# A graph network's edge sort: ranks three spans ahead, the first table inside the sort's loop, edge loads of 112 + 15 + 1 partitions

### What is the reference?

```python
def conv(x, row, col, edge_type, w, W, b):          # three times: z1, z2, z3
    deg = segment_sum(ones, col)                    # in-degree
    dis = where(deg > 0, deg ** -0.5, 0)
    xw = einsum('ni,tio->tno', x, W)                # 4 edge types: the "table"
    out = segment_sum(xw[edge_type, col] * (dis[row] * dis[col] * w)[:, None], row)
    return leaky_relu(out + b, 0.01)
x = layernorm(x + (x + z1 + z2 + z3) / 4)
# then one graph-attention layer (2 heads): softmax over the edges of each
# destination, weighted sum of the source rows, bias, residual, layernorm
```

### What was edited?

The edge arrays are loaded by transfers to 112, 15 and 1 partitions. Degree counts are followed at once by the products that place the bins; the edge values are prepared between them and the sort. In the sort, one-hot, totals, scan, `diag` and ranks run three spans ahead instead of two, and the reduction of `picked` over 50 bins becomes an addition of 24 columns onto 24 others and a reduction over 26. Each span makes one block of the first table: ScalarE copies the block's rows to `node`, TensorE transposes it, ScalarE copies the transpose, TensorE multiplies, and ScalarE scales into `rows` a step later. To free banks, `packed` and the bank of the sums have one buffer instead of two. Not shown: semaphore counts, and the moved lines of the preparation, whose text is unchanged.

```diff
+        node = sb("node", [P, 2, P])
...
-        packed = sb("packed", [P, 2, PARTS * BW], BF16, spans)
+        packed = sb("packed", [P, PARTS * BW], BF16, spans)
...
+        def of_block(q, lag):
+            return q.i is not None or 0 <= q.base + lag < NB
...
-                body = flat[0:1, 0:(P - 1) * COLS].rearrange("o (p c) -> (o p) c", p=P - 1)
-                sp.dma_start(tile[0:P - 1, :], body).then_inc(s_in[name], 16)
+                for low, high in ((0, P - 16), (P - 16, P - 1)):
+                    part = flat[0:1, low * COLS:high * COLS].rearrange("o (p c) -> (o p) c", p=high - low)
+                    sp.dma_start(tile[low:high, :], part).then_inc(s_in[name], 16)
                 sp.dma_start(tile[P - 1:P, 0:LAST_COLS], flat[0:1, (P - 1) * COLS:]).then_inc(s_in[name], 16)
...
             act.wait_ge(s_z[0], 1)
-            table(0)
+            act.wait_ge(s_in["x"], 32)
+            act.wait_ge(s_vals, 1)
             def span_body(q):
+                if q.live(-1):
+                    act.wait_ge(s_sums, q.at(-1, 2, 2))
+                    nc.scalar.copy(packed[:, :], bank[4][:, 0:PARTS * BW]).then_inc(s_packed, 1)
+                if of_block(q, -2):
+                    b = q.at(-2)
+                    act.wait_ge(s_tm, q.at(-2, 1, 1))
+                    if of_block(q, -6):
+                        act.wait_ge(s_tw[q.slot(-2)], q.landed(-6))
+                    nc.scalar.activation(rows[:, q.slot(-2), :], bank[5][:, :], ACT.Copy,
+                                         scale=inv_deg[:, bass.ds(b, 1)]).then_inc(s_tr, 1)
                 if q.live(2):
                     w = q.slot(2) % 2
                     if q.live(0):
@@ -716,10 +733,6 @@
                     nc.scalar.copy(val2[:, w, :, :, :],
                                    spread(vals[:, :, span].rearrange("p v c -> p c v").unsqueeze(3),
                                           [P, SPAN, PARTS, 2])).then_inc(s_val2, 1)
-                if q.live(0):
-                    w = q.slot(0) % 2
...
                 if q.live(-1):
...
+                if of_block(q, -1):
+                    act.wait_ge(s_tT, q.at(-1, 1, 1))
+                    nc.scalar.copy(nodeT[:, q.slot(-1) % 2, :], bank[6][:, P:2 * P]).then_inc(s_tc, 1)
+                if of_block(q, 0):
+                    nc.scalar.copy(node[:, q.slot(0) % 2, :].unsqueeze(1), xs[:, bass.ds(q.at(0), 1), :]
+                                   ).then_inc(s_node, 1)
+            run_steps(act, SORT, 6, 3, span_body)
...
+            count_sources()
+            start_groups()
+            end_blocks()
+            pass_groups()
+            list_tiles()
             pe.wait_ge(s_in["w"], 64)
-            table(0, xs, w_all[:, 0, :])
...
-            pe.wait_ge(s_tr, NB)
...
             def body(q):
-                if q.live(2):
-                    pe.wait_ge(s_keys, q.at(2, 1, 1))
-                    if q.live(1):
-                        pe.wait_ge(s_first, q.at(1, 1, 1))
+                if q.live(3):
+                    pe.wait_ge(s_keys, q.at(3, 1, 1))
+                    if q.live(2):
+                        pe.wait_ge(s_first, q.at(2, 1, 1))
+                    if of_block(q, -2):
+                        pe.wait_ge(s_tc, q.at(-2, 1, 1))
                     for c in range(SPAN):
-                        last = total(c, q.slot(2) % 2, q.slot(2))
+                        last = total(c, q.slot(3) % 2, q.slot(3))
                     last.then_inc(s_total, 1)
                 if q.live(-1):
-                    w = q.slot(-1) % 2
                     pe.wait_ge(s_packed, q.at(-1, 1, 1))
...
+                                                packed[:, n * BW:(n + 1) * BW], scale[:, :],
...
                 if q.live(0):
-                    w = q.slot(0) % 2
-                    if q.live(-2):
-                        pe.wait_ge(s_packed, q.at(-2, 1, 1))
...
                         for n, c in enumerate(range(cs.start, cs.stop)):
-                            last = nc.tensor.matmul(bank[4 + w][:, 0:PARTS * BW], p_hot[:, h, n, :],
+                            last = nc.tensor.matmul(bank[4][:, 0:PARTS * BW], p_hot[:, h, n, :],
...
-                    pe.wait_ge(s_diag, q.at(2, 1, 1))
+                if of_block(q, -1):
+                    if q.live(3):
+                        pe.wait_ge(s_first, q.at(3, 1, 1))
+                    pe.wait_ge(s_node, q.at(-1, 1, 1))
+                    nc.tensor.transpose(bank[6][:, P:2 * P], node[:, q.slot(-1) % 2, :], ident[:, :]
+                                        ).then_inc(s_tT, 1)
+                if q.live(3):
+                    pe.wait_ge(s_diag, q.at(3, 1, 1))
                     for g, cs in enumerate(GROUPS):
-                        if q.live(1):
-                            pe.wait_ge(s_ranked, q.at(1, len(GROUPS), g + 1))
+                        if q.live(2):
+                            pe.wait_ge(s_ranked, q.at(2, len(GROUPS), g + 1))
                         n = cs.stop - cs.start
                         flat = bank[g][:, 0:n * BW]
                         nc.tensor.matmul(flat, before_b[:, :],
-                                         hot[:, q.slot(2), cs, :].rearrange("p c b -> p (c b)"),
+                                         hot[:, q.slot(3), cs, :].rearrange("p c b -> p (c b)"),
...
-                                         diag[:, q.slot(2) % 2, cs, :].rearrange("p c b -> p (c b)"),
...
-            run_steps(pe, SORT, 2, 2, body)
...
+                    nc.tensor.matmul(bank[5][:, :], nodeT[:, q.slot(-1) % 2, :], w_all[:, 0, :],
+                                     start=True, stop=True).then_inc(s_tm, 1)
+            run_steps(pe, SORT, 5, 3, body)
...
+            dve.wait_ge(s_fewer, BW)
             dve.sem_inc(s_sqrt, 1)
-            dve.wait_ge(s_sqrt, 2)
-            chain(V.reciprocal(inv_deg[:, :], inv_deg[:, :]))
-            chain(V.tensor_tensor(inv_deg[:, :], inv_deg[:, :], deg_mask[:, :], ALU.mult))
-            dve.sem_inc(s_z[0], 1)
...
+            chain(V.memset(fewer[:, 0:2], 0.0))
+            chain(V.scalar_tensor_tensor(src_count[:, :], fewer[:, 1:BW + 1], -2.0, fewer[:, 0:BW],
+                                         ALU.mult, ALU.add))
+            chain(V.tensor_tensor(src_count[:, :], src_count[:, :], fewer[:, 2:], ALU.add))
+            dve.sem_inc(s_count, 1)
...
+            dve.wait_ge(s_sqrt, 2)
+            chain(V.reciprocal(inv_deg[:, :], inv_deg[:, :]))
+            chain(V.tensor_tensor(inv_deg[:, :], inv_deg[:, :], deg_mask[:, :], ALU.mult))
+            dve.sem_inc(s_z[0], 1)
+            chain(V.tensor_copy(dst_f[:, :], dst_i[:, :]))
+            dve.sem_inc(s_dst, 1)
...
             dve.sem_inc(s_count, 1)
+            chain(V.tensor_copy(tmp_i[:, :], row_f[:, :]))
...
+            dve.sem_inc(s_vals, 1)
...
-                k2, w2, w1, w0 = q.slot(2), q.slot(2) % 2, q.slot(1) % 2, q.slot(0) % 2
+                k3, w3, w1, w0 = q.slot(3), q.slot(3) % 2, q.slot(1) % 2, q.slot(0) % 2
...
-                if q.live(2):
-                    if q.live(-2):
-                        dve.wait_ge(s_pv, q.at(-2, 2, 2))
-                    span = bass.ds(q.at(2, SPAN), SPAN)
-                    one_hot(hot[:, k2, :, :], src_hi[:, span, :], iota_b).then_inc(s_keys, 1)
+                if q.live(3):
+                    if q.live(-1):
+                        dve.wait_ge(s_pv, q.at(-1, 2, 2))
+                    span = bass.ds(q.at(3, SPAN), SPAN)
+                    one_hot(hot[:, k3, :, :], src_hi[:, span, :], iota_b).then_inc(s_keys, 1)
                 if q.live(1):
                     dve.wait_ge(s_keys, q.at(1, 1, 1))
                     dve.wait_ge(s_ranked, q.at(1, len(GROUPS), len(GROUPS)))
                     V.tensor_tensor(picked[:, :, :], ranked[:, w1, :, :], hot[:, q.slot(1), :, :], ALU.mult
...
                 if q.live(0):
+                    k0 = q.slot(0)
+                    dve.wait_ge(s_at, q.at(0, 2, 1))
+                    if q.live(-4):
+                        dve.wait_ge(s_wrote, q.at(-4, 16, 16))
+                    V.tensor_copy(at_u[:, k0:k0 + 1], at_f[:, k0:k0 + 1]).then_inc(s_at2, 1)
                     dve.wait_ge(s_pos2, q.at(0, 1, 1))
                     put(0)
                 if q.live(1):
                     dve.wait_ge(s_picked, q.at(1, 1, 1))
-                    V.tensor_reduce(pos_f[:, w1, :], picked[:, :, :], AX.X, ALU.add).then_inc(s_pos, 1)
+                    V.tensor_tensor(picked[:, :, 0:24], picked[:, :, 0:24], picked[:, :, 26:BW], ALU.add
+                                    ).then_inc(s_pos, 1)
                 if q.live(0):
                     dve.wait_ge(s_val2, q.at(0, 1, 1))
                     weigh(0)
...
+                if q.live(1):
+                    dve.wait_ge(s_pos, q.at(1, 2, 1))
+                    V.tensor_reduce(pos_f[:, w1, :], picked[:, :, 0:26], AX.X, ALU.add).then_inc(s_pos, 1)
+                if q.live(3):
+                    dve.wait_ge(s_total, q.at(3, 1, 1))
```

(213 more changed lines are left out.)

3 lines of the change are left out of this document (removed).

### What did one profiled run look like?

How to read it: one execution, slowest core, us unless ns; L and a number is a source line. 1 busy time by engine, 2 the same in 40 slices (tenths; PEclk the granted TensorE clock), 3 DMA queues, 4 the chain that set the end, 5 groups by cost and what they waited for, 6 DMA issues and landing times.

```text
span 10025.7 us, 126588 instructions
## 1 busy us (share of the span) xinstructions
PE 5524.3 (55%) x28835; PEld 4212.4 (42%) x28835; DVE 5764.1 (57%) x21782; ACT 2047.8 (20%) x6293; POOL 6536.0 (65%) x6891
## 2 busy tenths in 40 slices
PE   3666444444444544444445444444444777777775
PEld 2333333333333333333333333333333666666664
DVE  7677544444444444444444444444446888888887
ACT  3222100000000100000001000000003777777774
POOL 0000377777777577777775777777774777777775
PEclk9777655555555655555556555555556666666665
DMA  1100122222122322222223222222222222222224
GB/s 50 53 5 5 30 52 52 52 53 52 52 52 51 89 52 52 52 52 52 52 52 88 52 52 52 53 52 52 52 52 44 55 55 55 55 55 55 55 55 48
DMA packets 390322, 514.82 MB, mean 51 GB/s; under 512 B 243373, under 2 KB 258434, under 8 KB 390274
## 3 DMA queue, kind: packets, MB, share of 16 engines
q0 software_dynamic: 220416, 455.28, 19.5%
q1 hardware_dynamic: 169858, 59.00, 2.3%
HBM read 460.44 MB, written 53.33 MB: 51 GB/s over the span
## 4 chain that ended last, share of the span: by engine, by line
POOL 50%; issue 23%; ACT 7%; DVE 7%; DMA 6%; PE 5%; POOLq 0%; another core or an unknown queue 0%; DVEq 0%; SPq 0%; ACTq 0%
POOL g_rows L624 45%; ACT a_cand L777 6%; DMA a_rows<-gat_table,a_src 5%; POOL a_rows L653 5%; PE wide L897 2%; PE bank L822 1%; DVE v_hot L1159 1%; DVE a_msg L1426 1%; DVE pos_f L1186 1%; DVE lo_hot L1012 1%; PE bank L911 1%; PE bank L908 1%; DVE xs L1334 0%; ACT a_hot L770 0%; DMA g_rows<-gcn_table,g_idx 0%
## 5 line engine op out<-in xcount | busy, mean ns | idle before, releaser
L624 POOL DMA_INDIRECT g_rows<-gcn_table,g_idx x4980 | 4723.2, 948 | 1686.9 <-issue 1469.8
L940 PE MATMUL bank<-g_rows,g_hot 128*128 128x128 f32 x9960 | 2978.3, 452 | 3310.1 <-DVE acc L1293 2224.1
L940 PEld LDWEIGHTS bank<-g_rows,g_hot 128*128 128x128 f32 x9960 | 2260.1, 311 | 4029.2 <-DMA g_rows<-gcn_table,g_idx 1648.4
L1293 DVE TENSOR_TENSOR acc<-acc,bank 128x128 f32 x4980 | 1433.3, 288 | 3462.4 <-PE bank L940 2821.7
L653 POOL DMA_INDIRECT a_rows<-gat_table,a_src x1804 | 1707.3, 946 | 566.1 <-issue 415.7
L1278 DVE TENSOR_SCALAR g_hot<-iota,g_lw 128x128 f32<-128x128 f32 x4980 | 1323.8, 365 | 35.0 <-issue 34.8
L777 ACT ACTIVATE a_cand<-a_miss,a_rows 128x128 f32<-128x128 bf16 x3608 | 1102.8, 388 | 637.8 <-DMA a_rows<-gat_table,a_src 637.8
L961 PE MATMUL wide<-ident,a_cand 128*128 128x128 f32 x3608 | 751.5, 376 | 424.5 <-ACT a_cand L777 418.5
L686 ACT COPY nodeT<-wide 128x128 f32<-128x128 f32 x147 | 37.6, 258 | 4212.3 <-PE wide L828 4212.3
L982 PE MATMUL bank<-a_msg,a_hot 128*128 128x130 f32 x3608 | 838.0, 405 | 0.0
L961 PEld LDWEIGHTS wide<-ident,a_cand 128*128 128x128 f32 x3608 | 599.7, 195 | 541.5 <-ACT a_cand L777 452.1
(11 more groups left out here) (231 smaller groups left out, 4372.3 us busy)
## 6 DMA issues: line engine op xcount, KB each, us to landing
g_rows<-gcn_table,g_idx POOLq DMA_INDIRECT x4980, 2.5
gcn_table<-rows SPq DMA_DIRECT2D x147, 256.0 KB, 2.0
a_rows<-gat_table,a_src POOLq DMA_INDIRECT x1804
a_src<-by_dst_src SPq DMA_DIRECT2D x451, 2.0 KB
a_dst<-by_dst_dst SPq DMA_DIRECT2D x451, 2.0 KB
gat_table<-acc SPq DMA_DIRECT2D x7, 462.0 KB
out_x<-xs SPq DMA_DIRECT2D x6, 448.0 KB
gcn_slots<-nothing SPq DMA_DIRECT2D x4, 643.5 KB, 7.0
```

Source lines behind the costliest of these rows:

```text
L624: pool.indirect_dma_start(out=g_rows[:, q.slot(0), t, :], out_offset=None, in_=gcn_table, in_offset=bass.IndirectOffsetOnAxis(ap=g_idx[:, ...
L940: last = nc.tensor.matmul(sum_of(g), g_hot[:, j, k, :], g_rows[:, j, k, :], start=(t == 0), stop=(t == GCN.tiles - 1))
L1293: V.tensor_tensor(dst_ap, dst_ap, sum_of(g).unsqueeze(1), ALU.add).then_inc(add, 1)
```

### How long did it take before?

| what | us |
|---|---|
| median of 3 runs | 10016.5 (10016.49 to 10016.98) |
| the profiled execution, its own time | 10027.46 |
| span of its trace | 10025.7 |
| POOL busy | 6536.0 (65%) |
| DVE busy | 5764.1 (57%) |
| PE busy | 5524.3 (55%) |
| ACT busy | 2047.8 (20%) |

### What was predicted before the run?

The prediction took VectorE's waits and work on the path before the first gather to set the end, with the sort's span bound by VectorE at 11.9 us: -55 - 52 - 175 + 8 = -274, so 9742 us, range 9700 to 9795.

### What happened to the run time?

Run time went down by 2.8%.

The changed kernel takes 9730.93 us (median of 4, 9729.92 to 9733.25), the kernel before 10016.64 us in the same comparison: a ratio of 0.9715, 95% interval 0.9698 to 0.9732, or 285.7 us less. The prediction was 9742 us, 9700 to 9795.

A forecast was written before the change was run, and what follows sets the result against it.

The forecast's parts named there:

- Edge loads: VectorE's idle 31.20 us for source ids and 28.74 us for destinations shrinks, leaving 5 of 60 us: -55 us.
- Before the sort: VectorE's idle 39.66 us behind the first table and 2.13 and 11.98 us for counting products are mostly removed: -52 us.
- The sort: Ranks one more span ahead remove VectorE's 3.23 us wait; with the reduction change, 52 x 3.36 = -175 us; filling +8 us.
- new waits: In the sort, 0.17 us of the 3.53 us gain per span was left for them.
- The additional filling step: In the sort, one more step of filling costs two thirds of a span: +8 us.
- The shorter reduction: In the sort, 1.76 us becomes an addition of about 0.5 us and a reduction of 0.95 us: -0.3 us a span.
- TensorE close to VectorE's limit: In the sort, TensorE's added table block per span may bring it close to VectorE's 11.9 us; hence the upper end, 9795 us.
- at least 0.8 us: TensorE's cost for one table block per span in the sort, taken as 39.66 / 49.
- the forecast's way to a slower kernel: In the sort, table handoffs tie TensorE's and ScalarE's queues, the 3.23 us wait stays: 10,117 us; unlikely, chance of slower 0.03.

### Why was the prediction right?

The forecast was that VectorE waits in three stretches ahead of the first gather, that the change removes these waits, and that the kernel takes 9742 us; measured were 9730.93 us, from 10016.64. The main cause of the gain is the sort's loop: VectorE waited 3.23 us a span (116.3 us in 36 of the 52 spans) for ranks that were computed only two spans ahead, and with ranks three spans ahead it waits for them no more. With that part alone the kernel took 9852.47 us, 169.2 us less than before, and the sort fell from 803.6 to 634.6 us.

- **Edge loads, forecast -55 us: -55.6 us in the trace,** and 56.4 us less with the loads alone. That the 127 partitions are what is slow was inferred from a fast transfer over 128 partitions that was a store, not a load; the run with the loads alone bore it out. The 799.7 KB to 127 partitions had taken some 30 us each, with a DMA share of 0.06, one engine of 16; as 112 + 15 + 1 the share is 1.02 and the source ids are in use at 7.81 us, in place of 35.30. The Trainium skill, "DMA: Bandwidth & Descriptors", section "Why a DMA increments its semaphore by 16 and not by 1", states that the largest number up to 16 that divides the slowest dimension of both sides sets how many engines carry a transfer, one for 127 partitions; the traces agree for 127 partitions (share 0.06) and for 112 + 15 + 1 (share 1.02), and fit it for destinations loaded as 111 + 16 + 1, in use at 24.57 us in place of 11.36.
- **Before the sort, forecast -52 us: -54.4 us.** The waits of 39.66, 2.13 and 11.98 us sum to 53.8. With the table put back in front of the sort, a wait of 61.78 us returned and the kernel took 9787.55 us; this wait is longer than 39.66 because the value preparation now stands behind it.
- **The sort, forecast -175 + 8 = -167 us: -178.8 us.** This is the term that was mis-sized, by 12 us. The forecast left 0.17 us a span, 8.8 us in all, for new waits; measured were 3.5 us in 39 spans, 0.09 each. The additional filling step, put at 8 us, cost 4.7: up to the first full span there were two steps in 12.4 us and are three in 17.1. The shorter reduction was sized about rightly: 0.974 + 0.529 us for 1.76; between two sorts that have the ranks ahead and no table in them, the one with the split reduction is 13.5 us shorter (621.1 against 634.6). VectorE's busy time fell by 18.7 us, some 5 more than the split explains; the forecast had no term for that.
- **TensorE close to VectorE's limit, the reason for the upper end: it did not come to bear, in part by luck.** TensorE was busy for 495.21 of 624.80 us. A block of the table costs it more than the forecast's "at least 0.8 us", which was a wait of VectorE divided by the blocks: 43.9 + 12.4 us in 39 spans, 1.44 each. But the granted clock rose from 0.72 to 0.94, on which the forecast had no term; at 0.72 the same work would take up to 646 us by estimate (495.21 x 0.94 / 0.72, as if all of it went with the clock), more than VectorE's 612.73. The clock is not the cause of the gain from the ranks: with the ranks ahead alone it was 0.77, and the sort was already down to 634.6 us.
- **Not foreseen: +2.5 us behind the sort,** where GpSimd's scatters had fallen behind (see the last section).

That the handoffs of the table would tie up the queues, the forecast's way to a slower kernel, did not happen: against a sort without them, 49 blocks lengthened the loop by 4 to 6 us.

### What carries over to other kernels?

When the busiest engine of a loop waits each round for the product of another, look at how many rounds ahead that product is started, and price one more round by the wait times the number of rounds, less one round of filling. Work that stands in front of such a loop can go into it for nearly nothing when the engines that do it have time to spare there: here 49 blocks cost 4 to 6 us in the loop and some 60 in front of it. And a load whose partition count divides badly, as 127 does, is worth splitting into one that divides by 16 and a rest: some 28 us for each of two waits here.

### What did the hardware show that was not expected?

GpSimd's scatter of a span's records, 0.92 us in the kernel before, can take 5 to 10 us, and what decides it goes with the instruction that VectorE runs beside it. The same group in the sorts of four kernels (count | busy us, mean ns | idle before): the kernel before, the ranks ahead alone, the changed kernel, and the changed kernel with the table in front.

```profile
L503 POOL DMA_INDIRECT gcn_slots<-run,at_u x50 | 46.5, 930 | 1074.4 <-issue 1074.4
```

```profile
L503 POOL DMA_INDIRECT gcn_slots<-run,at_u x49 | 126.3, 2578 | 827.3 <-issue 824.8 <-DMA gcn_slots<-run,at_u 2.5
```

```profile
L509 POOL DMA_INDIRECT gcn_slots<-run,at_u x49 | 283.5, 5785 | 551.1 <-issue 542.3 <-DMA gcn_slots<-run,at_u 8.8
```

```profile
L509 POOL DMA_INDIRECT gcn_slots<-run,at_u x50 | 439.3, 8786 | 450.2 <-issue 336.3 <-DMA gcn_slots<-run,at_u 111.4 <-DVE at_u L1204 2.5
```

In the kernel before, 49 of the 50 scatters start and end within the reduction of `picked`, 1.76 us long, and not in VectorE's wait, which is over by then. One of them, and its reduction (start, us, instruction):

```profile
605.44 0.92 POOL L503 DMA_INDIRECT gcn_slots<-run,at_u  x1 [14.69 <-issue]
```

```profile
605.09 1.76 DVE L1186 TENSOR_REDUCE pos_f<-picked 128x31 f32<-128x1550 bf16 x1
```

With the ranks ahead alone VectorE's wait is gone and the reduction is still 1.75 us long. There 32 scatters start within 0.97 us of the reduction's start and take 0.92 us; 15 start 1.03 us or more after it, while the reduction still runs, and take about 5 us. So the lost wait is not what makes them slow. In the other two kernels the split leaves a reduction of 0.97 us. With the table in front, GpSimd's and VectorE's timelines show where the long ones end:

```profile
594.88 9.22 POOL L509 DMA_INDIRECT gcn_slots<-run,at_u  x1 [2.51 <-DMA gcn_slots<-run,at_u]
606.47 9.36 POOL L509 DMA_INDIRECT gcn_slots<-run,at_u  x1 [2.37 <-DMA gcn_slots<-run,at_u]
```

```profile
603.23 0.97 DVE L1216 TENSOR_REDUCE pos_f<-picked 128x31 f32<-128x806 bf16 x1
...
614.96 0.98 DVE L1216 TENSOR_REDUCE pos_f<-picked 128x31 f32<-128x806 bf16 x1
```

The scatters end at 604.10 and 615.83 us, each within the last 0.15 us of a reduction, the one instruction of some length that isn't an element-wise operation on two tensors; 44 of that sort's 45 scatters of over 3 us end in one. There a scatter and its landing fill 11.7 us, a whole span, and VectorE waited 2.56 us for one at the end. In the changed kernel, between 500 and 580 us, every other scatter is long (about 9.5 us) and the others take about 1.4 us and end in no reduction; why is open. At the end of its sort one took 18.42 us, to 0.8 us after VectorE's last `v_hot`, and three more queued behind it, where before two were left: the likely source of the 2.5 us behind the sort. No run isolated it, but all six traces go that way: from the last `v_hot` to the first gather of sorted tiles they show 14.2 to 15.5 us with two left and 17.9 to 19.0 us with three.

The Trainium skill, "SBUF — State Buffer", section "Who interferes with whom", states that a VectorE instruction with two inputs in SBUF contends with a GpSimd instruction that reads SBUF, and that a reduction never contends. The scatters that are short within a reduction and those that end in one agree; the ones of 1.4 us, which run beside `v_hot` and `diag`, both products of two tensors, do not fit so simply. That the port is the mechanism was not tested here.
